# Two attention openings reordered: loads, the row of maxima, and sums shared by VectorE and GpSimd

**Profile.** One profiled execution on the slowest core, in us unless ns is written; L12 is line 12 of the kernel. 1 busy time (PEld: TensorE's weight loads), 2 busy tenths in 40 slices (PEclk: granted clock), 3 DMA queues, 4 the chain that ended last, 5 costly groups with the idle time before them and its releaser, 6 DMA issues. The chain is left out here.

```text
span 1727.1 us, 26636 instructions
## 1 busy us (share of the span) xinstructions
PE 1658.7 (96%) x8648; PEld 832.9 (48%) x8648; DVE 1071.3 (62%) x2232; ACT 846.9 (49%) x1653; POOL 746.2 (43%) x669
## 2 busy tenths in 40 slices
PE   9899999999999999999999967999999999998998
PEld 6333333333334554788888833333333333336664
DVE  5887888778875773222222267788787787863221
ACT  1377767776663331222222210666666767653543
POOL 5847565756102776111111157766766643000000
PEclk9899999999999999999999988999999999998999
DMA  7454555355317201899999677888777745204000
GB/s 203 78 94 104 112 113 104 84 110 101 59 32 262 96 22 32 285 349 348 350 350 353 227 221 129 152 167 147 151 156 157 137 93 100 64 13 159 0 0 12
DMA packets 121215, 247.27 MB, mean 143 GB/s; under 512 B 24467, under 2 KB 25875, under 8 KB 120725
## 3 DMA queue, kind: packets, MB, share of 16 engines
q1 hardware_dynamic: 90804, 186.21, 41.0%
q0 software_dynamic: 20480, 42.04, 11.9%
q10 hardware_dynamic: 9824, 17.70, 2.9%
HBM read 153.05 MB, written 40.47 MB: 112 GB/s over the span
## 5 line engine op out<-in xcount | busy, mean ns | idle before, releaser
L849 DVE TENSOR_REDUCE a1mx<-a1sc 128x1 f32<-128x512 f32 x512 | 331.6, 683 | 94.2 <-PE a1sc L601 93.1
L849 DVE TENSOR_REDUCE a0mx<-a0sc 128x1 f32<-128x512 f32 x512 | 327.9, 683 | 80.5 <-PE a0sc L601 80.0
L788 ACT ACTIVATE a1probs<-a1st 128x512 f32<-128x512 f32 x512 | 277.6, 594 | 149.3 <-PE a1st L622 146.3
L788 ACT ACTIVATE a0probs<-a0st 128x512 f32<-128x512 f32 x512 | 277.6, 594 | 149.1 <-PE a0st L622 146.7
L1333 PEld LDWEIGHTS m0up<-m0gxT,m0w 128*128 128x128 f32 x1536 | 181.4, 192 | 31.6 <-issue 31.4
L1333 PE MATMUL m0up<-m0gxT,m0w 128*128 128x128 f32 x1536 | 182.0, 275 | 1.6 <-ACT m0gxT L1398 1.6
L1578 POOL DMA_INDIRECT m0gx<-token_rows,m0tokens x64 | 61.0, 954 | 238.3 <-PE m0tp L1312 227.8
L636 PE MATMUL a1o_ps<-a1probs,a1vz 128*32 128x512 f32 x1024 | 138.1, 612 | 0.2 <-ACT a1probs L788 0.2
L636 PE MATMUL a0o_ps<-a0probs,a0vz 128*32 128x512 f32 x1024 | 138.1, 612 | 0.2 <-ACT a0probs L788 0.2
L622 PE MATMUL a1st<-a1qst,a1kst 49*128 49x512 f32 x512 | 130.5, 503 | 7.3 <-DMA a1qst<-a1mrow 7.2
L622 PE MATMUL a0st<-a0qst,a0kst 49*128 49x512 f32 x512 | 130.2, 502 | 5.5 <-DMA a0qst<-a0mrow 5.5
(11 more groups left out here) (273 smaller groups left out, 2604.9 us busy)
## 6 DMA issues: line engine op xcount, KB each, us to landing
m0w<-in_gate_up SPq DMA_DIRECT2D x64, 768.0 KB, 6.2
m0w<-in_down SPq DMA_DIRECT2D x64, 256.0 KB, 6.7
expert_rows<-m0eo ACTq DMA_DIRECT2D x64, 256.0 KB, 7.1
a0kst<-a0halves SPq DMA_DIRECT2D x96, 128.0 KB, 4.4
a1kst<-a1halves SPq DMA_DIRECT2D x96, 128.0 KB
a0qst<-a0halves SPq DMA_DIRECT2D x93, 128.0 KB, 4.5
a1qst<-a1halves SPq DMA_DIRECT2D x93, 128.0 KB
m0w<-in_down SPq DMA_DIRECT2D x64, 128.0 KB, 8.4
```

Source lines behind the costliest of these rows:

```text
L788: nc.scalar.activation(probs[g % PROBS][:, 2 * pair + e, :], st[:, n % BANKS, :], ACT.Exp, scale=scale).then_inc(exp_set, 1)
L849: dve.tensor_reduce(mx[q % 2][:, col:col + 1], sc[:, sc_use[gs, j] % BANKS, :], AX.X, ALU.max, negate=True).then_inc(max_set, 1)
```

**Starting point.**

| what | value |
|---|---|
| median of 3 runs | 1728.37 us |
| profiled execution, its own time | 1728.89 us |
| its span | 1727.1 us |
| TensorE busy (PE) | 1658.7 us, 96% |
| VectorE busy (DVE) | 1071.3 us, 62% |
| ScalarE busy (ACT) | 846.9 us, 49% |
| GpSimd busy (POOL) | 746.2 us, 43% |
| mean granted clock of TensorE | 0.983 |

**Reference program.**

```python
x = x + _L0_xattn_ref(_layernorm(x), ctx_2048, ctx_2048, encoding, Wq, bq, Wk, bk, Wv, bv, Wm, bm)
x = x + _L0_ffn_ref(_layernorm(x), ...)      # scores of 64 experts, top 6, each token's six rows summed
x = x + _L1_xattn_ref(_layernorm(x), ctx_2048, Wq, bq, Wk, bk, Wv, bv, Wo, bo)
x = x + _L1_ffn_ref(_layernorm(x), ...)
# one attention, 16 heads of 16 channels, 512 positions, per batch:
q, k, v = Wq @ xn + bq, Wk @ ctx + bk, Wv @ ctx + bv     # attention 0: q and k turned by the encoding
out = Wo @ (softmax(q.T @ k / 4) @ v) + bo
```

**Modification.** Second attention: tile 1 of batch 0 gets its own semaphore for its last three gathers, so the first three additions can start before those land; the six additions of tile 1 of batch 1 go from VectorE to GpSimd; the bias of the outputs is made before them; the parts of k1 are cut on VectorE, those of q1 alone on GpSimd; batch 1's moments are spread among the maxima from group 3 on; 18 warm-up products in place of 14. First attention: X's batches 2 to 7 are loaded once q0's stack is in; 6 warm-up products in place of 4. Both: the first row of maxima is sent before q1's stack.

```diff
+    def in_sem(self, b, t, k):
+        return self.late_in if (b, t) == (0, 1) and k >= TOP // 2 else self.rows_in[b][t]
+    def rounds_before(self, b, t, k):
+        return TOP * (b // 2) + k - (TOP // 2 if (b % 2, t) == (0, 1) else 0)
...
-    def first_on_vector(self, dve, b, t, buffers):
-        dve.wait_ge(self.rows_in[b][t], 16 * TOP)
+    def first_on_vector(self, dve, b, t, buffers, choices=range(TOP)):
         i = CT * b + t
-        for k in range(TOP):
+        for k in choices:
+            dve.wait_ge(self.in_sem(b, t, k), 16 * (TOP // 2 if (b, t) == (0, 1) else TOP))
             dve.tensor_tensor(self.X[:, i, :], self.X[:, i, :], buffers[TOP * t + k], ALU.add)\
                .then_inc(self.rows_added, 1)
             dve.wait_ge(self.rows_added, TOP * i + k + 1)
+    def added_on_pool(self, pool, b, t, buffers, choices, chain):
+        i = CT * b + t
+        pool.wait_ge(self.rows_in[b][t], 16 * TOP)
+        for k in choices:
+            pool.tensor_tensor(self.X[:, i, :], self.X[:, i, :], buffers[TOP * t + k], ALU.add).then_inc(chain, 1)
+            pool.wait_ge(chain, k + 1)
...
             load_stacks("q0", 0, range(1))
             if not collected:
+                sp.wait_ge(stacks_in["q"], STACK_DMAS)
+                own(sp)
                 rows.on_sync(sp, range(2, B))
-            for name in ("k1", "q1"):
-                load_stacks(name, 0)
+            load_stacks("k1", 0)
             store_row_max(0)
+            load_stacks("q1", 0)
             load_stacks("k0", 1)
...
-                    keep_warm(sc[:, 0, :], 14 if collected else 2, N)
+                    keep_warm(sc[:, 0, :], 18 if collected else 2, N)
...
-            keep_warm(sc[:, 0, :], 4, N)
+            keep_warm(sc[:, 0, :], 4 if collected else 6, N)
...
             if collected:
                 ones_beside(dve)
                 cut_first("k0")
+                bias_of_outputs()
                 for t in range(CT):
                     rows.first_on_vector(dve, 0, t, BUFFERS[0])
                 moments_at_once(0)
...
             if collected:
-                rows.first_on_vector(dve, 1, 0, BUFFERS[1])
-            cut_first("q0")
-            dve.wait_ge(bo_made, 1)
-            dve.wait_ge(keys_in, key_dmas)
-            dve.tensor_tensor(bo_all[:], st[:, FIRST.index(("bo", 0)) - 1, 0:CT], biases[:, 3, :], ALU.add)\
-                   .then_inc(bo_set, 1)
-            for name in ("k1", "q1"):
-                shuffle_unit(name, 0)
-            if collected:
-                rows.first_on_vector(dve, 1, 1, BUFFERS[1])
-                moments_at_once(1)
+                rows.first_on_vector(dve, 1, 0, BUFFERS[1], range(TOP // 2))
+                cut_first("q0")
+                cut_first("k1")
+                rows.first_on_vector(dve, 1, 0, BUFFERS[1], range(TOP // 2, TOP))
+                moments = moments_of_batch(1)
             for gs in range(LEAD):
                 for j in range(QUAD):
                     maximum(gs, j)
+                    if gs >= MT - 1:
+                        for _ in range(2):
+                            next(moments, None)
...
             if collected:
                 for b in range(2):
                     rows.first_on_pool(pool, b, BUFFERS[b])
-                for k in range(3):
+                for k in range(2):
                     rows.round_on_pool(pool, 2, k)
+                    rows.added_on_pool(pool, 1, 1, BUFFERS[1], range(k * TOP // 2, (k + 1) * TOP // 2), pool_chain)
+                rows.round_on_pool(pool, 2, 2)
...
-            rotate_and_cut("k1", 0)
+            if not collected:
+                rotate_and_cut("k1", 0)
+            rotate_and_cut("q1", 0)
             if collected:
                 normalise(1)
                 rows.round_on_pool(pool, 2, 3)
-            rotate_and_cut("q1", 0)
             for n, name in enumerate(("k0", "q0")):
                 if collected:
                     rows.round_on_pool(pool, 2, 4 + n)
                 rotate_and_cut(name, 1)
```

More of the change, by code:

```diff
@@ L115, in __init__ @@
         self.rows_in = [[ctx.enter_context(nc.semaphore(f"rows_in{p}{t}")) for t in range(CT)] for p in range(2)]
+        self.late_in = ctx.enter_context(nc.semaphore("late_in"))
         self.rows_added = ctx.enter_context(nc.semaphore("rows_added"))
@@ L127, in first_on_pool @@
                 pool.indirect_dma_start(out=buffers[TOP * t + k], out_offset=None, in_=self.mem["expert_rows"],
-                                        in_offset=self.offset(CT * b + t, k)).then_inc(self.rows_in[b][t], 16)
+                                        in_offset=self.offset(CT * b + t, k)).then_inc(self.in_sem(b, t, k), 16)
     def round_on_pool(self, pool, b, k):
@@ L133, in round_on_pool @@
             rows_in = self.rows_in[b % 2][t]
-            if TOP * (b // 2) + k:
-                pool.wait_ge(rows_in, 16 * (TOP * (b // 2) + k))
+            pool.wait_ge(rows_in, 16 * self.rounds_before(b, t, k))
             pool.sem_inc(self.mem["passed"], 1)
@@ L146, in first_on_vector @@
             dve.wait_ge(self.rows_added, TOP * i + k + 1)
+    def added_on_pool(self, pool, b, t, buffers, choices, chain):
[4 more added lines that the diff above has]
+            pool.wait_ge(chain, k + 1)
     def stats_on_vector(self, dve, b, t):
-        dve.wait_ge(self.rows_in[b % 2][t], 16 * TOP * (b // 2 + 1))
+        dve.wait_ge(self.rows_in[b % 2][t], 16 * self.rounds_before(b, t, TOP))
         return dve.bn_stats(self.mem["stats"][:, CT * b + t, :], self.X[:, CT * b + t, :])
@@ L856, in cut_first @@
                 dve.wait_ge(qf_set, m + 1)
-                q = qf[m][:]
-                hi, lo = (halves[m][:, n, :] for n in range(2))
+                if m >= 2:
+                    dve.wait_ge(stacks_in[name[0]], STACK_DMAS)
+                    own(dve)
+                q = qf[m % 2][:]
+                hi, lo = (halves[m % 2][:, n, :] for n in range(2))
                 if rotary:
@@ L872, in moments_of_batch @@
                 for t in range(CT):
+                    if collected and (b, t) == (1, 1):
+                        dve.wait_ge(pool_chain, TOP)
+                        own(dve)
                     stats_chained.begin(rows.stats_on_vector(dve, b, t))
@@ L888, in moments_at_once, with bias_of_outputs @@
                 dve.wait_ge(mem["moments_chain"], norm.done(b))
+            def bias_of_outputs():
+                dve.wait_ge(bo_made, 1)
+                dve.wait_ge(keys_in, key_dmas)
+                dve.tensor_tensor(bo_all[:], st[:, FIRST.index(("bo", 0)) - 1, 0:CT], biases[:, 3, :], ALU.add)\
+                   .then_inc(bo_set, 1)
             if collected:
@@ L907, in _ @@
                 cut_first("k0")
+            moments = iter(())
             if collected:
-                rows.first_on_vector(dve, 1, 0, BUFFERS[1])
-            cut_first("q0")
-            dve.wait_ge(bo_made, 1)
-            dve.wait_ge(keys_in, key_dmas)
-            dve.tensor_tensor(bo_all[:], st[:, FIRST.index(("bo", 0)) - 1, 0:CT], biases[:, 3, :], ALU.add)\
-                   .then_inc(bo_set, 1)
-            for name in ("k1", "q1"):
-                shuffle_unit(name, 0)
-            if collected:
-                rows.first_on_vector(dve, 1, 1, BUFFERS[1])
-                moments_at_once(1)
+                rows.first_on_vector(dve, 1, 0, BUFFERS[1], range(TOP // 2))
[3 more added lines that the diff above has]
+                moments = moments_of_batch(1)
+            else:
+                cut_first("q0")
+                bias_of_outputs()
+                for name in ("k1", "q1"):
+                    shuffle_unit(name, 0)
             for gs in range(LEAD):
@@ L1054, in _ @@
                     rows.first_on_pool(pool, b, BUFFERS[b])
-                for k in range(3):
+                for k in range(2):
                     rows.round_on_pool(pool, 2, k)
+                    rows.added_on_pool(pool, 1, 1, BUFFERS[1], range(k * TOP // 2, (k + 1) * TOP // 2), pool_chain)
+                chained = TOP
+                rows.round_on_pool(pool, 2, 2)
             else:
```

**Outcome.** New time over old: 1.0046, so close to no change.

The changed kernel took 1737.55 us (median of 7 runs, 1732.35 to 1744.04), the kernel before 1728.77 us in the same comparison (7 runs, 1727.36 to 1733.74): a ratio of 1.0046, 95% interval 1.0025 to 1.0066. It is slower by about 8 us. The profiled execution took 1736.11 us with a span of 1734.4 us; before, the span was 1727.1 us.

The account below looks back on a forecast made before the run. TensorE, busy 96% of the span, was taken as the bound, so only idle or slow stretches in the two openings could give time: 1728.4 + 0.5 (second attention) + 1.2 (first) = 1730 us, 1723 to 1733 in 8 of 10 cases.

Parts of the forecast that it names:

- The mechanism I named: Second attention, step 1: VectorE, then TensorE, stands for GpSimd's sixth gather round, giving back the 8 us; opening 0.5 us slower.
- the wait for the first row of maxima: Second attention, before the first shifted scores: sending the row earlier removes TensorE's wait of 6.66 us.
- the sixth round 2 to 3 us later: GpSimd, second attention: six additions, 8.1 us, against 4.7 of cutting removed; round 2 to 3 us later, rows there near 1087 to 1089.
- a mere cost of 4 us on VectorE: Second attention's opening: batch 1's moments, now among the maxima, cost 4 us of step 0's gain.
- The first scores 6 us sooner: Second attention: split sums, query product at full clock and output bias out of the way bring first scores 6 us forward.
- the 2.2 that I had reckoned with: Second attention's opening: the split sums bring the normalised X about 2.2 us forward.
- Step 0, forecast 8 us sooner: Second attention's first shifted scores: start about 8 us sooner, near 1071 us in place of 1079.49.
- The first attention 1.2 us later: First attention's opening: six warm-up products cost 1.75 us more, row's wait only 0.53; ends about 1.2 us later.

**Why the prediction was wrong, and what it had right.**

I forecast no measurable change, 1730 us within 1723 to 1733; the kernel took 1737.55 us, 8 us over the kernel before. Step 0 below is the first step of the second attention that takes shifted scores; the opening is all that comes before it.

**Main cause.** VectorE's moments (mean and variance) of batch 1 were taken from before the maxima, where they ended at 1050.5 us, and spread among them, where they ended at 1072.8. GpSimd's normalisation of batch 1 needs them. It came at 1059.5 us in the kernel before, without a wait, and at 1073.0 in the changed one, where GpSimd stood 5.5 us for them; the other 8 us of that lateness were there before the wait, 1.6 of them from the first attention. Behind it in GpSimd's fixed order stand the last gather rounds and the cutting of batch 1's stacks, which came 11 us late. With the moments worked out at once again (and the six additions back on VectorE) the kernel took 1732.31 us, a ratio to the kernel before of 1.0012 (0.9998 to 1.0025). With the additions back alone it had been 1.0035 (1.0021 to 1.0050). The difference, 0.0023, is some 4 us of the 8; with these intervals it could be anything from under 1 to 7 us. The longer warm-up of the first attention is 1 to 2 us by the traces. What remains, some 2 us, is within what the intervals leave open; the runs with single parts put back (1.0037, 1.0035, 1.0033 against the change's 1.0046) all overlap it, and its cause stays open.

**The mechanism I named was at work.** The prediction said that a sooner step 0 would be given back in step 1, because VectorE would stand for GpSimd's sixth gather round, and TensorE with it. So it was: VectorE stood 3.46 and 2.35 us, and TensorE 2.03 and 3.14 us for VectorE, in step 2. But there were no 8 us to give back, for step 0 was late itself. It also said that the wait for the first row of maxima would vanish, and it did (6.66 us before, none after).

**The term that failed: the sixth round 2 to 3 us later.** It was issued 11.1 us later (1088.9 in place of 1077.8 us), or 9.5 counted from the start of the layer. I reckoned only with GpSimd's own work, 8.1 us of additions more against 4.7 us of cutting less, and put its wait for the moments at nothing. That wait was 5.5 us; without it some 4 of the 9.5 us are left, near what I had. With the moments at once and the additions back the round was 3.0 us later than in the kernel before, VectorE did not stand for it, and the kernel was level with the one before within its interval. What I treated as a mere cost of 4 us on VectorE, the moments among the maxima, was the chain: I had read who runs the moments, not who waits for their end. The additions, which I had priced, cost little here: with them back on VectorE GpSimd reached its wait for the moments 2.0 us sooner and issued the round 1.3 us sooner, for it then stood 5.63 and 3.95 us for its own gathers to land. What they would cost without that wait no run shows.

**The first scores 6 us sooner: they were 1 us sooner,** 2.7 us counted from the start of the layer. The split additions brought the normalised X 1.0 us forward by that count, not the 2.2 that I had reckoned with. The query product, at full clock, ended 0.9 us sooner than before, but q0's stack, issued from 1041.2 on with copies that took up to 2.1 us to issue, was in only at 1052.0. TensorE stopped for 3.8 us and went on at half clock, two maxima in 1.87 us in place of 1.20. Step 0, forecast 8 us sooner, came 4.2 us later. This is not the cause of the loss: with 9 warm-up products before the first scores in place of 4, step 0 began 4 us sooner, at 1079.6, and the kernel took 1735.15 us (1.0037, 1.0021 to 1.0053); with the moments at once and the additions back, step 0 was as late as in the changed kernel and the kernel was level with the one before within its interval.

**The first attention 1.2 us later:** its step 0 came 1.06 us later and the layer behind it 1.6, right in kind and near in size. Two more warm-up products took 1.7 us, with nothing to cover for: with 4 products the scores there follow without a wait as well (at 34.47 us in place of 36.61).

**What I did not see at all:** SyncE's queue. With VectorE's wait removed by starting batch 2's moments three steps later the kernel took 1739.35 us, no faster, because the second row of maxima stood behind the copy of a stack that GpSimd had cut late, and TensorE waited 11.92 us for it. In the kernel before, that same row was already waited for by 0.58 us at 1097.98: there was hardly any slack to lose on GpSimd.

**What to carry to other kernels.**

Before work is spread out or moved behind other work, look for whoever waits for its last instruction: seventeen short operations between maxima (the two longest took 0.64 us) are cheap in busy time, but their end moved by 22 us, and a second engine with a fixed order carried that to everything behind. An idle engine's early start is worth nothing where the same in-order queue has a later job that is as late as ever; follow two or three steps past the place that the change speeds up. And when the removal of one wait gains nothing, look for a second way from the same late engine: here VectorE's wait and SyncE's order both ended at TensorE, and what helped was to free GpSimd of its wait.

**What the runs showed of the hardware.**

In this opening the granted clock of TensorE kept its level through the same sequence of work. Pairs of 48-row score products with a warm-up product between them ran at 1.00 (2.4 GHz) from 1053 to 1073 in the kernel before, which had come in warm; in the changed kernel, which had come in after a stop of 3.8 us, the same sequence stood at 0.50 to 0.52 (1.2 GHz) for over 30 us, with TensorE recorded as busy 11.00 of 11 us. Stops of 1.66 us (additions back on VectorE) and 2.33 us (4 warm-up products in the first attention) before the first scores were followed by 0.50 as well. With 9 warm-up products it came in at 1.00 and fell to 0.50 at 1064, while TensorE stood, 0.67 us and then 1.34 us, for maxima that had the moments between them. The Trainium skill, "TensorE: Matmul & The Clock Gate", section "Part 1: The HAM clock gate", says that the default state is throttled and that activity releases it. The fall after the stop agrees. But here a TensorE that the profile shows busy for all of 11 us stayed at 1.2 GHz: the busy column alone does not tell whether the clock will come back.

How long a stack takes to land is not told by the kind of traffic beside it alone. q0's stack in the second opening of the changed kernel landed in a median of 6.3 us (copies issued by SyncE) and 7.2 us (by ScalarE), with GpSimd's gathers as 51.6% of 16 engines' time in that stretch. In the first opening of the kernel before, with the loads of X beside it and no gathers, it was 6.9 and 7.9 us. With those loads moved behind it, in the changed kernel, it was 6.9 and 7.8 us: that part of the change brought q0's stack no sooner.
